# The first batch tile of a split-precision layer as one pass of 512 columns, with its loads and casts reordered

## The edit

The first tile becomes one pass of 512 columns (v = 0), so every later tile's number falls by one. Its x is loaded in four parts of four steps each instead of three parts for either half. ScalarE casts the weights some steps ahead of x; the row of Wc is loaded after the third slice of W1; GpSimd fills three rows of C after each step from the fourth on, instead of all 31 after the last; and the split of the second weight block begins earlier: ScalarE and GpSimd do its first four steps before the second tile, and run three steps ahead in it. The warm-up has 32 matmuls instead of 22. Lines that only follow from the new numbering are left out.

```diff
-V_B = TILES + 1
+V_B = TILES
 V_END = V_B + TILES
 LAG = HL_SLOTS
-WARM_UP = 22
+WARM_UP = 32
...
-C_AT = KT - 6
-X_PART1_AT = 3
-X_PART2_AT = 8
-PAR_AT = 5
-X_HALF1_AT = 6
-LEFT_AT = 5
+NC = NF * (NF - 1) // 2
+C_AT = KT - 3
+WC_AT = 2
+W_AHEAD, W_LEAD = 4, 3
+PAR_AT = KT - 3
+FILL_FROM, FILL_BY = 3, 3
+PARTS = tuple((k, k + 4) for k in range(0, KT, 4))
+X_SP = {0: 0, 2: 1, 5: 2, 8: 3}
+X_ACT = {2: 2, 5: 3}
+X1_LEFT_AT, X1_RIGHT_AT = 9, 12
 LEFT, RIGHT = slice(0, NT // 2), slice(NT // 2, NT)
-PARTS = ((0, 4), (4, 8), (8, KT))
+TURNED = (2, 3, 4, 5, 7, 8, 9, 11, 12, 13, 15, KT)
...
-        x_part = [[sem(f"x_part{h}{i}") for i in range(len(PARTS))] for h in range(2)]
-        x_first = sem("x_first")
+        x_part = [sem(f"x_part{i}") for i in range(len(PARTS))]
...
-        W_FROM = (0, 2, V_B)
+        W_FROM = (0, 1, V_B)
...
-                eng.dma_start(x_raw[32 * q:32 * q + 32, HALVES[half], 32 * lo:32 * hi],
-                              x_v[0, :, HALVES[half], P * lo + q * wide:P * lo + (q + 1) * wide]
-                              ).then_inc(x_part[half][part], 16)
-        def load_x(eng, n, quarters, done, groups=slice(0, BLKS), cols=slice(0, NT)):
+                eng.dma_start(x_raw[32 * q:32 * q + 32, :, 32 * lo:32 * hi],
+                              x_v[0, :, :, P * lo + q * wide:P * lo + (q + 1) * wide]).then_inc(x_part[part], 16)
...
-            load_w1(0, 0)
-            load_part(sp, 0, 0, (0, 1))
-            for k in range(1, X_PART1_AT):
+            for k in range(KT):
                 load_w1(0, k)
-            load_part(sp, 0, 1, (0, 1))
-            for k in range(X_PART1_AT, X_PART2_AT):
-                load_w1(0, k)
-            load_part(sp, 0, 2, (0, 1))
-            for k in range(X_PART2_AT, KT):
-                load_w1(0, k)
-            for part in range(len(PARTS)):
-                load_part(sp, 1, part, (0, 1))
+                if k in X_SP:
+                    load_part(sp, X_SP[k], (0, 1))
+                if k == WC_AT:
+                    sp.dma_start(wc_pairs, Wc[HO:HO + NC, :].rearrange("a o -> o a").to_broadcast([P, NC])
+                                 ).then_inc(c_loaded, 16)
...
-            sp.dma_start(wc_pairs, Wc[HO:HO + NC, :].rearrange("a o -> o a").to_broadcast([P, NC])).then_inc(c_loaded, 16)
-            reload_x(sp, 1, 1, (0, 1), x_first, HALVES[0])
-            for k in range(TILES):
-                load_w1(1, k)
-            sp.wait_ge(turned, KT + KT // 2)
-            load_x(sp, 1, (0, 1), x_left, HALVES[1], LEFT)
-            sp.wait_ge(turned, 2 * KT)
-            load_x(sp, 1, (0, 1), x_loaded, HALVES[1], RIGHT)
+            sp.wait_ge(w_hi, TILES)
+            load_w1(1, 0)
+            load_w1(1, 1)
+            sp.wait_ge(turned, KT // 2)
+            load_x(sp, 1, (0, 1), x_left, LEFT)
+            sp.wait_ge(turned, KT)
+            load_x(sp, 1, (0, 1), x_loaded, RIGHT)
+            load_w1(1, 2)
+            load_w1(1, 3)
             sp.wait_ge(c_split, 2)
             for k in range(TILES, KT):
...
+            def fill_c(rows):
+                if rows.start == 0:
+                    pool.wait_ge(pool_set, 7)
+                    pool.wait_ge(c_loaded, 16)
+                for i in rows:
                     n = NF - 1 - i
+                    at = i * (2 * NF - i - 1) // 2
                     pool.tensor_scalar(c_rows_of[:, i, i + 1:NF], wc_pairs[:, at:at + n], row_is[:, i:i + 1], None,
                                        ALU.mult).then_inc(c_rows, 1)
-                    at += n
...
             for k in range(KT):
                 lo_of_w1(0, k)
-            fill_c()
+                if k >= FILL_FROM:
+                    at = (k - FILL_FROM) * FILL_BY
+                    fill_c(range(min(at, NF - 1), min(at + FILL_BY, NF - 1)))
+            for k in range(W_AHEAD):
+                lo_of_w1(1, k)
             for k in range(KT):
-                lo_of_w1(1, k)
-                x_plus_lo(2, k)
+                if k and k + W_LEAD < KT:
+                    lo_of_w1(1, k + W_LEAD)
+                x_plus_lo(1, k)
             with pool.Fori(2, TILES) as n:
                 for k in range(KT):
-                    x_plus_lo(n + 1, k)
...
+            def cast_by(k):
+                return min(KT, k + 2 + max(k, 0) // 4)
...
+            hi_of_w1(0, 0)
+            load_part(act, 1, (2, 3))
             for k in range(KT):
-                hi_of_w1(0, k)
-                if k in (0, 2):
-                    load_part(act, 0, 1 + k // 2, (2, 3))
-                if X_HALF1_AT <= k < X_HALF1_AT + len(PARTS):
-                    load_part(act, 1, k - X_HALF1_AT, (2, 3))
-                hi_of_x(0, k, True, slice(0, HB), first=True)
-            reload_x(act, 1, 1, (2, 3), x_first, HALVES[0])
-            for k in range(KT):
-                hi_of_x(1, k, True, slice(HB, NT))
-                if k == LEFT_AT:
-                    act.wait_ge(turned, KT + KT // 2)
-                    load_x(act, 1, (2, 3), x_left, HALVES[1], LEFT)
-                if k == KT // 2:
-                    act.wait_ge(turned, 2 * KT)
-                    load_x(act, 1, (2, 3), x_loaded, HALVES[1], RIGHT)
-                if k == KT - 2:
+                hi_of_x(0, k, True, first=True)
+                for w in range(cast_by(k - 1), cast_by(k)):
+                    hi_of_w1(0, w)
+                    if w in X_ACT:
+                        load_part(act, X_ACT[w], (2, 3))
+                if k == X1_LEFT_AT:
+                    act.wait_ge(turned, KT // 2)
+                    load_x(act, 1, (2, 3), x_left, LEFT)
+                if k == X1_RIGHT_AT:
+                    act.wait_ge(turned, KT)
+                    load_x(act, 1, (2, 3), x_loaded, RIGHT)
+                if KT - 3 <= k < KT - 1:
+                    hi_of_w1(1, k - KT + 3)
+                if k == KT - 1:
                     act.wait_ge(c_built, 2)
                     act.copy(c_hl[:, 0, :], c_full[:, :, :].rearrange("p j e -> p (j e)")).then_inc(c_split, 1)
+            for k in range(2, W_AHEAD):
+                hi_of_w1(1, k)
             act.wait_ge(par_ready, 1)
             act.wait_ge(w_lo, KT)
             for k in range(KT):
                 if k == HL_SLOTS - 1:
-                    relu1(0, 2, 0)
-                hi_of_w1(1, k)
-                hi_of_x(2, k, True)
+                    relu1(0, 1, 0)
+                hi_of_x(1, k, True)
+                if k and k + W_LEAD < KT:
+                    hi_of_w1(1, k + W_LEAD)
...
-            def tile1(v, pairs=None, cols=slice(0, NT), weights=None, reuse_banks=True, turn_constants=False):
...
-                    hi, lo = x_hl[:, k % HL_SLOTS, 0, cols], x_hl[:, k % HL_SLOTS, 1, cols]
...
@@ -553,12 +561,10 @@
             pe.wait_ge(pool_set, 1)
             for _ in range(WARM_UP):
                 pe.matmul(ps[7][:, 0:P], ones[:, :], ones[:, :], start=True, stop=True)
-            tile1(0, cols=slice(0, HB), weights=0, reuse_banks=False)
-            tile1(1, cols=slice(HB, NT), reuse_banks=False, turn_constants=True)
-            tile1(2, pairs=0, weights=1)
+            tile1(0, weights=0, reuse_banks=False, turn_constants=True)
+            tile1(1, pairs=0, weights=1)
             with pe.Fori(2, TILES) as n:
-                tile1(n + 1, pairs=n - 1)
+                tile1(n, pairs=n - 1)
             tile1(V_B, pairs=TILES - 1, weights=2)
...
+            def turn_first(k):
+                lo, hi = PARTS[PART_OF[k]]
+                if k == lo:
+                    dve.wait_ge(x_part[PART_OF[k]], 64)
+                dve.transpose(turned_slot(True, k),
+                              x_raw[:, :, 32 * lo:32 * hi].rearrange("p b (a t e) -> p b a t e", t=hi - lo, e=DK)[:, :, :, k - lo, :]
+                              ).then_inc(turned, 1)
...
+            def first_tile():
+                for kk in range(TURNED[0]):
+                    turn_first(kk)
                 for k in range(KT):
-                    lo_of_x(0, k, True, slice(0, HB), True)
-                    if k + 2 < KT:
-                        turn(0, k + 2, True, 0, False)
-                    else:
-                        turn(1, k + 2 - KT, True, 1, False)
...
-            def second_half():
-                for k in range(KT):
-                    lo_of_x(1, k, True, slice(HB, NT), False)
-                    for kk in (2 * k + 2, 2 * k + 3):
-                        if kk < KT:
-                            turn(1, kk, True, 1, False)
-                    if k >= KT - 3:
...
+                    lo_of_x(0, k, True, first=True)
+                    if k + 1 < len(TURNED):
+                        for kk in range(TURNED[k], TURNED[k + 1]):
+                            turn_first(kk)
                     if k == C_AT:
                         build_c()
-                    if k == KT - 2:
+                    if k == KT - 1:
                         add_transpose_of_c()
...
+                dve.wait_ge(par_turned, 1)
```

(157 more changed lines are left out.)

## What the kernel has to compute

```python
gram = jnp.einsum('bnd,bmd->bnm', x, x)            # x: 2048 x 32 x 64, float32
pairs = gram[:, _IU, _JU]                          # the 496 pairs i < j
flat = x.reshape(x.shape[0], -1)                   # 2048 x 2048
h = _batchnorm(jax.nn.relu(flat @ W1 + b1), g1, beta1)   # W1: 2048 x 1024
h = _batchnorm(jax.nn.relu(h @ W2 + b2), g2, beta2)      # W2: 1024 x 512
hof = h @ W3 + b3
inter = jnp.concatenate([hof, pairs], axis=1)
return inter @ Wc + bc                             # 2048 x 1
```

## Baseline

| what | value |
|---|---|
| time, median of 3 runs | 494.62 us (494.44 to 496.05) |
| the profiled execution's own time | 494.68 us |
| its span in the profile | 493.0 us |
| TensorE matmul busy | 484.0 us (98%) |
| VectorE busy | 347.7 us (71%) |
| ScalarE busy | 167.8 us (34%) |
| GpSimd busy | 166.9 us (34%) |
| TensorE share of the chain that ended last | 91% |

### Profiler output for the unedited kernel

How to read it: one execution, slowest core, us unless ns; L and a number is a source line. 1 busy time by engine, 2 the same in 40 slices (tenths; PEclk the granted TensorE clock), 3 DMA queues, 4 the chain that set the end, 5 groups by cost and what they waited for, 6 DMA issues and landing times.

```text
span 493.0 us, 7292 instructions
## 1 busy us (share of the span) xinstructions
PE 484.0 (98%) x2328; PEld 405.0 (82%) x2328; DVE 347.7 (71%) x590; ACT 167.8 (34%) x291; POOL 166.9 (34%) x154
## 2 busy tenths in 40 slices
PE   9999799999999999999999999999999999999996
PEld 9999788888888888888888888888888888888883
DVE  3995799799858995789879824843785574642576
ACT  4642543332221422353324222422433372342321
POOL 5958399973444343667970000000000000000000
PEclk9999999999999999999999999999999999999999
DMA  9999435900590039722950193069013000000000
GB/s 218 325 258 299 134 93 143 260 3 1 115 227 1 0 74 265 194 64 86 242 101 1 41 234 68 0 145 195 0 28 143 16 1 1 0 0 0 1 1 2
DMA packets 31628, 49.06 MB, mean 100 GB/s; under 512 B 2760, under 2 KB 11116, under 8 KB 31600
## 3 DMA queue, kind: packets, MB, share of 16 engines
q1 hardware_dynamic: 20368, 31.94, 25.3%
q10 hardware_dynamic: 11232, 16.78, 14.4%
HBM read 48.70 MB, written 0.01 MB: 99 GB/s over the span
## 4 chain that ended last, share of the span: by engine, by line
PE 91%; DMA 5%; DVE 2%; ACT 1%; issue 0%; ACTq 0%; DVEq 0%
PE ps L514 28%; PE ps L515 28%; PE ps L516 28%; DMA x_raw<-in_r_x_dram 4%; PE ps L540 3%; PE ps L541 3%; DMA h<-in_L_rec_W_dram 1%; DVE sum_in L879 1%; DVE x_hl L680 1%; ACT x_hl L388 1%; ACT w_hl L382 0%; DVE st L841 0%; PE ps L592 0%; ACT x_raw L502 0%; DVE xT L669 0%
## 5 line engine op out<-in xcount | busy, mean ns | idle before, releaser
L514 PE MATMUL ps<-x_hl,w_hl 128*128 128x512 f32 (+1 forms) x576 | 212.3, 369 | 3.3 <-DVE x_hl L680 1.6
L515 PE MATMUL ps<-x_hl,w_hl 128*128 128x512 f32 (+1 forms) x576 | 211.7, 368 | 0.0
L516 PE MATMUL ps<-x_hl,w_hl 128*128 128x512 f32 (+1 forms) x576 | 210.8, 366 | 0.0
L514 PEld LDWEIGHTS ps<-x_hl,w_hl 128*128 128x128 f32 x576 | 108.4, 188 | 23.4 <-ACT x_hl L388 3.8
L516 PEld LDWEIGHTS ps<-x_hl,w_hl 128*128 128x128 f32 x576 | 108.6, 189 | 18.6
L515 PEld LDWEIGHTS ps<-x_hl,w_hl 128*128 128x128 f32 x576 | 108.5, 188 | 17.6
L388 ACT CAST x_hl<-xT 128x512 fp32r<-128x512 f32 (+1 forms) x96 | 56.0, 585 | 151.5 <-PE ps L516 82.4
L680 DVE TENSOR_TENSOR x_hl<-xT,x_hl 128x512 fp32r<-128x512 f32 (+1 forms) x96 | 69.8, 729 | 48.4 <-ACT x_hl L388 47.2
L347 POOL TENSOR_TENSOR w_hl<-h,w_hl 128x512 fp32r<-128x512 f32 x48 | 69.3, 1454 | 16.9 <-issue 11.4
L680 DVE TENSOR_TENSOR x_hl<-h,x_hl 128x512 fp32r<-128x512 f32 (+1 forms) x48 | 41.6, 871 | 29.1 <-ACT x_hl L388 27.7
L353 POOL TENSOR_TENSOR xT<-xT,x_hl 128x512 f32<-128x512 f32 x32 | 43.7, 1366 | 36.3 <-DVE x_hl L680 35.0
(11 more groups left out here) (95 smaller groups left out, 351.3 us busy)
## 6 DMA issues: line engine op xcount, KB each, us to landing
h<-in_L_rec_W_dram SPq DMA_DIRECT2D x48, 256.0 KB, 6.7
x_raw<-in_r_x_dram ACTq DMA_DIRECT2D x12, 1024.0 KB, 14.9
x_raw<-in_r_x_dram SPq DMA_DIRECT2D x12, 1024.0 KB, 12.3
x_raw<-in_r_x_dram SPq DMA_DIRECT2D x8, 256.0 KB, 10.9
x_raw<-in_r_x_dram ACTq DMA_DIRECT2D x8, 256.0 KB, 11.5
x_raw<-in_L_rec_W_dram SPq DMA_DIRECT2D x1, 2048.0 KB, 9.2
x_raw<-in_r_x_dram ACTq DMA_DIRECT2D x8, 128.0 KB, 6.9
x_raw<-in_r_x_dram SPq DMA_DIRECT2D x8, 128.0 KB, 8.8
```

What stands on the lines that cost most here:

```text
L514: pe.matmul(acc, w_hi_ap, x_hi_ap, start=start, stop=False)
L515: pe.matmul(acc, w_hi_ap, x_lo_ap, start=False, stop=False)
L516: return pe.matmul(acc, w_lo_ap, x_hi_ap, start=False, stop=stop)
```

## Expected

TensorE was taken to bound the kernel. First product 11.0, first tile 44.7 and idle time 3.7 us sum to a second-tile start at 59.4 us against 59.83; with 0.2 us gained, 494.6 us, range 492.8 to 497.0.

## Measured

The edit cost 0.93% of the run time.

| what | before | after |
|---|---|---|
| time, median of 4 runs | 494.53 us (494.37 to 496.05) | 499.13 us (498.72 to 499.81) |
| ratio after / before | | 1.0093, 95% interval 1.0065 to 1.0122 |
| span of the profiled execution | 493.0 us | 498.1 us |
| its own time | 494.68 us | 499.81 us |
| first product | 8.88 us | 12.02 us |

The account below looks back on a forecast made before the run.

Parts of the forecast that it names:

- TensorE bounds the kernel, and only the start of the second tile counts.: TensorE is busy throughout between 60 and 100 us; the change acts only ahead of the second tile's first matmul.
- The first product at 11.0 us: Start of the kernel: ten more warm-up matmuls of 0.2 us each move the first product from 8.88 to 11.0 us.
- The first tile in 44.7 us: First tile as one pass: 192 products at 0.23 us, 44.2 us, plus two small transposes, about 0.5 us.
- An idle time of 3.7 us in place of 1.58: Ahead of the second tile: TensorE idles 3.7 us, as weight casts ahead of the ReLU wait for loads.
- Behind it nothing changes.: After the second tile's start the kernel runs as before, so about 0.4 us is gained, put at 0.2 us.
- The slow case of 497 us: Strongest way to a slower end: part one's data 1 us late and the weight loads 1.5 us later, giving 497 us.

## Looking back

### Why the prediction was wrong

The kernel became 4.6 us slower (499.13 us against 494.53) because TensorE idles for 4 to 5 us between the first and the second tile, waiting for a ReLU that ScalarE's order puts behind five other casts, and then runs the next 9 to 14 matmuls at 1.2 GHz, 0.43 us each instead of 0.23. With the ReLU moved up two steps and nothing else changed the kernel took 492.71 us, 6.1 less than unchanged (498.83 us in a second round of runs) and 1.1 under the kernel before (493.8 us in both rounds). That is the whole loss and a little more. In the traces of the two kernels, the first product comes 3.1 us later, the first tile is 3.5 us shorter, and the idle time behind it is 2.4 us longer. So the second tile starts 2.1 us later; its first step, at the half clock, adds 2.8 us, and the end of the kernel 0.3.

Point by point:

- **TensorE bounds the kernel, and only the start of the second tile counts.** This held, but only as far as the pace was taken as fixed. Behind that start the two traces differ in two places where the clock fell: the second tile's first step, 6.06 us instead of 3.29, and the last eight matmuls, 0.93 us instead of 0.64.
- **The first product at 11.0 us.** It came at 12.02 us in the profiled execution, 1.0 later, because the first part of x landed at 9.83 us and the cast and the subtraction had to follow; in the traces of the experiments, which leave this start as it is, it came between 11.08 and 11.66 us. The term was up to 1.0 us too small.
- **The first tile in 44.7 us (44.2 for the products, 0.5 for transposes).** It took 45.9 us (12.02 to 57.9). Left out was a wait of 1.44 us at step 14, where the kernel before waits 1.21 us: one small scaling on VectorE was held for 2.8 us while GpSimd's subtractions for the second weight block, which now begin early, ran. With GpSimd made to wait that scaling took 0.33 us at most, and with the ReLU moved as well the tile took 44.4 us, close to the 44.7 of the sum. The Trainium skill ("SBUF — State Buffer", Who interferes with whom) has VectorE and GpSimd share a pair of ports, which a VectorE scaling can take when it runs in a mode that uses both; whoever issues first then holds the pair for its whole instruction, and the other is fully blocked. The trace agrees that the scaling is blocked, with 2.8 us against 0.24 us for the same scaling; that is longer even than one GpSimd subtraction of 1.3 us. Which mode the scaling ran in, the trace does not show.
- **An idle time of 3.7 us in place of 1.58.** The size came near, 4.01 us, and the position in ScalarE's order was right, but the size was partly luck. The terms given (0.9 for the add and the cast, 2.5 for the load, 2.6 for the casts and the ReLU, less 2.8 for the last step) add up to 3.2 us and not to 3.7. And the reason given, that two casts wait for loads which wait for the split pair matrix, was wrong: the first cast began 0.52 us after the one ahead of it, with no idle time. Moving those casts behind the ReLU took the gap only to 3.05 us. The rest is x of the second tile, turned only after the pair matrix is split, with its casts ahead of the ReLU.
- **"Behind it nothing changes."** This is the step that failed, and it is what put the time outside the range. The prediction counted a gap of 3.7 us as 3.7 us. It did not look at how long TensorE had idled in a row before: 1.58 us at most beside the second tile, with the clock at 1.00 throughout. The longer gap halved the clock, for 2.77 us more. With the same gap filled by 18 warm-up matmuls the kernel took 496.15 us, 2.7 less, which is inside the range, and its first step 3.31 us. The Trainium skill ("TensorE: Matmul & The Clock Gate", What's actually happening) says that the clock is gated by how busy the engine has been of late. The trace agrees, with 0.50 of the full clock behind the idle time.
- **The slow case of 497 us.** It had one delay of 1 us at the start, which came, and one of 1.5 us in the loads, which did not; the 2.77 us of half clock were in neither.

The second tile can start earlier than in the kernel before: with the ReLU moved up and GpSimd made to wait it starts at 56.31 us, 3.5 us earlier. Of this 2.5 us are the earlier end of the first tile (55.75 against 58.25 us) and 1.0 the shorter wait behind it. The two traced executions differ by 3.3 us (491.36 against 494.68), the medians by 1.7 (492.10 against 493.8). No run shows what the one pass gives by itself.

What stays open: why the clock was down for 6.8 us in three of the four traces that have the half clock at the second tile, and for 3.4 us in the fourth; and why making GpSimd wait, on top of the ReLU's move, gained 0.6 us by the medians where the traces show the second tile 0.95 us earlier. The late landing of x at the start, and an earlier turning of the second tile's x, were not tried by themselves.

### What to carry to other kernels

Price a new gap on TensorE twice: once as idle time, and once as what it does to the clock behind it; compare its length with the longest gap that the old trace shows at full clock. One trace does not settle the second price: the time at the half clock differed between executions of the same kernel. When casts are moved ahead on an engine that runs in order, look at what else in its queue frees a bank of PSUM for the matmul: the ReLU that frees it goes first, the casts for steps to come go behind. And where GpSimd's work is moved earlier, look at what small VectorE operations it now runs beside.

### What the runs showed of the hardware

- A gap of 4.0 us, and one of 3.05 us too, dropped the granted clock from 1.00 to 0.50 in the traced executions; gaps of 1.0 to 1.6 us, in the kernel before and in these runs, did not. TensorE had been idle for 3.2 us when the clock fell in the changed kernel, for 2.2 us in its second trace and for 2.3 us with the 3.05 us gap. With GpSimd made to wait it fell 0.2 us behind a gap of 4.0 us.
- The same kernel need not lose each time: with the weight casts behind the ReLU, one of ten executions took 494.85 us at a mean clock of 0.999, and two 498.1 and 498.5 us at 0.99.
- The clock stayed at 1.2 GHz for 6.8 us in three traces and for 3.4 us in one. What it cost depends on how much of that passed in the gap: 14, 14, 9 and 9 matmuls in four traces were slow, worth about 2.8, 2.8, 1.8 and 1.6 us.
- At the kernel's end, with small matmuls around a gap of 1.78 us, the clock fell about 1.0 us behind that gap in the changed kernel's trace, and held through those matmuls in its second trace and in the kernel before.
- A scaling of 32 elements a partition on VectorE, 0.24 us by itself, took 2.82 us beside GpSimd's subtractions of about 1.3 us each: longer than two of them, which ran back to back.
